# Eight-core macaron transformer: the attention between the two stacks rewritten with premultiplied weights, and the instruction orders of the stacks changed

## Chip, cores and metric

One Trainium2 chip, all eight cores, one launch. There is no traffic between the cores. The metric is the device time in microseconds (us) of the slowest core; lower is better. Engines: PE (TensorE), DVE (VectorE), ACT (ScalarE), POOL (GpSimd) and SP (SyncE, which issues the DMAs).

## What is computed

Four sequences of 512 tokens with 128 features. A six-layer stack F, a plain attention between, and F once more with the same weights:

```python
x = x + 0.5 * F(layernorm(x))
x = x + attn(layernorm(x))
x = x + 0.5 * F(layernorm(x))

def attn(x):                      # one head of 128, no mask, no scale
    k, q, v = x @ Wk.T, x @ Wq.T, x @ Wv.T
    ak = k @ Wa.T
    alpha = softmax(q @ ak.T)     # 512 x 512 in each sequence
    return alpha @ (v @ Wb.T)
```

A layer of F is a local attention (16 heads of 64, windows of 32, keys of the own and the preceding window, l2-normalised and rotated queries and keys) with residual, and a gated GELU block of width 341 with layer norm and residual. Both read a state in which half of the features is shifted by one token.

## The kernel before

**Work on a core.** Two cores have the same sequence. Each does all 512 tokens in the first stack and in the attention; in the second stack each keeps its own 352 tokens and the tokens that these still need. The columns of a core are 160 to 511 (`FREE` = 160, `OWN` = 352); a core that holds the first part of a sequence moves columns 0 to 351 there, by a blend with `role` after the attention. The state is kept turned, with features on partitions and tokens on columns (`X`, `Z`).

**Steps and units.** A stack has 12 steps (`STACK_STEPS`), two for each layer: in the first stack two chunks of 256 tokens, in the second 256 and then 224 tokens, and 128. A step has four units (`GROUPS`), each of four heads. For each unit PE projects keys and queries (`keys`, `queries`, six matmuls each, from high and low parts of weights and state), ACT squares them, POOL adds the squares, PE sums them by head (`lengths`), DVE and ACT find the inverse root (`clamp_lengths`, `guess_lengths`, `root_lengths`), PE spreads it (`spread_keys`), DVE rotates and normalises (`key_products`, `query_products`, `normalise_keys`, with POOL's `rotate_keys`, `rotate_queries`), PE makes the `scores`, DVE, POOL and ACT the softmax (`maxima`, `subtract_max`, `scale_scores`, `exponentials`, `sum_rows`, `normalise_probs`), DVE transposes it, ACT and DVE place it in a band (`place_own`, `place_past`), PE multiplies it with the values (`heads`), ACT saves it (`save_values`), and PE projects out (`project_heads`). The end of a step is the feed-forward: `residual`, `centre`, `variance`, `spread_rstd`, `affine`, `gates`, `ups`, `hide`, `down`, and `finish`, which sets `Z` (`z_done`). Then `next_input` and `low_input` make the split input `xs` of the next step but one. `split_weights` splits weights for the next layer on ACT and then on POOL.

**Orders.** Every engine runs one queue in order. Its order in a stack is a list written out by hand, `body(n, u, unit, step)`, with u = 4n; `emit` calls it for each n and leaves out the units outside the stack. `unit(scores, u - 1)` is thus the scores of the last unit of step n - 1. Only the cyclic order counts: a list shifted by a whole step is the same order.

**Between the stacks.** DVE sets `X` after the last `finish`. `layer_norm(1)` (PE), `square_state`, `guess_state` (ACT), `centre_state`, `scale_state` (DVE) normalise 2 x 256 columns. `attention()` then makes k, q, v, ak and u one after the other on PE, with copies out of PSUM between; four score tiles of 128 queries x 512 keys; all four maxima ahead of the first row sum on DVE; the transposes of all four tiles ahead of one copy of each block of keys on ACT; and one product of 4 x 512 columns. DVE adds it, blends with `role`, and `layer_norm(2)` follows, then `shift_in(12)` on ACT and `low_input(12)` on DVE, which set the input of the second stack's first projection.

**DMA.** SP loads the next layer's weights in the slots of `LOAD_IN_SLOT`, behind waits on `w_low` (even steps) or `z_done` (odd steps).

Of the kernel before, what the change touches and what calls it, by code (L numbers as in the profile page):

```python
# [27 lines left out]
P = 128  # L28
# [26 lines left out]
NORMS = 2 * CTL * GH  # L55
GELU_TABLES = "gelu_and_others"
# [98 lines left out]
def macaron(nc, x_t, w_qk, w_v, w_o, w_1, w_2, vec, rot, rot2, mask, ident, a_w, sel, spread_sel, roles, out):  # L155
    with ExitStack() as ctx:
# [3 lines left out]
        def sem(name):  # L160
# [64 lines left out]
        A_k, A_q, A_v, A_ak, A_u = (v_flat[:, i, :] for i in range(5))  # L225
        A_probs = v_flat[:, 5:9, :]
        A_probs_t = heads_out[:].rearrange("p i s -> p (i s)").rearrange("p (i s) -> p i s", s=S)
        N_centred, N_squares = v_flat[:, 9, :], v_flat[:, 10, :]
# [14 lines left out]
        chunk = lambda c: slice(CT * c, CT * (c + 1))  # L243

# [33 lines left out]
        x_updated, x_chosen = sem("x_updated"), sem("x_chosen")  # L278
        a_k, a_q, a_v, a_kd, a_qd, a_vd, a_ak, a_akd, a_u, a_ud = (
            sem("a_" + s) for s in ("k", "q", "v", "kd", "qd", "vd", "ak", "akd", "u", "ud"))  # L280
        a_scores, a_max, a_exp, a_sum, a_isum, a_norm, a_tr, a_trd, a_out = (
            sem("a_" + s) for s in ("scores", "max", "exp", "sum", "isum", "norm", "tr", "trd", "out"))
# [53 lines left out]
        def _(sp):  # L336
# [54 lines left out]
            def body(n, u, unit, step):  # L391

                unit(load_parts, u)

                unit(load_parts, u + 2)
                step(next_rotary, n)
                unit(load_parts, u + 3)
                unit(load_parts, u - 3)
# [3 lines left out]
            sp.wait_ge(x_updated, 2)  # L402
# [5 lines left out]
        def _(pe):  # L408
# [17 lines left out]

            def layer_norm(k):

                for c in range(2):
                    if k == 0:  # L430
                        pe.wait_ge(state_in[c], 16)
                    mm(psum[:, c, 0:CT], mean_w[:], X[:, chunk(c)], start=True, stop=True).then_inc(n_mean, 1)
                for c in range(2):
                    pe.wait_ge(n_squared, 2 * k + c + 1)
                    sum_by_token(p_var[c], N_squares[:, chunk(c)], CT).then_inc(n_var, 1)
                pe.wait_ge(consts_in, CONSTS)
                for c in range(2):
                    pe.wait_ge(n_rstd, 2 * k + c + 1)
                    spread_by_token(psum[:, 2 + c, 0:CT], ln_rows[:, CTL * c:CTL * (c + 1)], CT).then_inc(n_spread, 1)

            def attention():
                wk_, wq_, wv_, wa_, wb_ = (attn_w[:, i, :] for i in range(5))
                z = Z[:, 1:1 + S]
                mm(psum[:, 0, :], wk_, z, start=True, stop=True).then_inc(a_k, 1)
                mm(psum[:, 1, :], wq_, z, start=True, stop=True).then_inc(a_q, 1)
# [1077 lines left out]
```

## Time and profile before

| | |
|---|---|
| median of 3 runs | 983.97 us (979.88 to 1028.72) |
| the profiled execution's own time | 980.21 us |
| its span, slowest core (core 4) | 978.4 us |
| spans of the eight cores | 970.1 to 978.4 us |
| mean granted TensorE clock | 0.932 (core 4), 0.933 (core 5), 0.950 to 0.956 (the others) |
| instructions | 31430 |

The profile is of core 4. The first stack ends at about 512 us, the attention between takes from there to about 553 us, and the second stack the rest. The granted clock is a share of 2.4 GHz; 0.50 is the lower of TensorE's two levels, 1.2 GHz, and 1.00 the upper.

### The profile page before, as it was taken

The numbers are of one execution on the slowest core, as the hardware profiler recorded it, in microseconds if no ns is written. First come the engines' busy times: TensorE is split into PE (matmuls) and PEld (weight loads), VectorE is DVE, ScalarE is ACT, GpSimd is POOL, SyncE is SP. The second block draws the span as 40 slices with busy tenths as digits, with TensorE's granted clock in tenths as the row PEclk, the third lists the DMA queues.
The fourth block names the chain that finished last, engine by engine and source line by source line (L and its number), as shares of the span: only waits on it lengthen the run. The fifth ranks groups of instructions, "written<-read, shape, count | busy, mean of one in ns | idle before, by whom it ended". The sixth has DMA issues, their size and how long they took to land.

```text
span 978.4 us, 31430 instructions; the slowest of 8 cores (970.1 to 978.4 us)
## 1 busy us (share of the span) xinstructions
PE 877.9 (90%) x11774; PEld 700.0 (72%) x11774; DVE 758.2 (77%) x1877; ACT 723.5 (74%) x1753; POOL 603.2 (62%) x655
## 2 busy tenths in 40 slices
PE   5989999999999999999778889999988988989885
PEld 4767777777777777777654667788777777777764
DVE  4798888888888889889624387787887987978862
ACT  3487888787888887877843347887788888887874
POOL 7686766857758758668500266567665775677530
PEclk9999999999999999999877568888999999999995
DMA  8300200310120030020300020030020200400000
GB/s 239 105 3 2 88 25 2 81 32 2 28 85 1 3 110 3 2 92 12 118 0 1 1 89 2 3 110 3 30 82 3 87 25 2 132 3 2 2 2 8
DMA packets 17493, 39.60 MB, mean 40 GB/s; under 512 B 2112, under 2 KB 6208, under 8 KB 17216
## 3 DMA queue, kind: packets, MB, share of 16 engines
q1 hardware_dynamic: 17344, 37.60, 12.5%
q8 instruction: 96, 1.57, 0.7%
q14 instruction: 53, 0.43, 0.2%
HBM read 37.41 MB, written 0.18 MB: 38 GB/s over the span
## 4 chain that ended last, share of the span: by engine, by line
issue 44%; POOL 41%; ACT 5%; PE 5%; DVE 2%; DMA 1%; POOLq 0%; SPq 0%; ACTq 0%; DVEq 0%
POOL square_sums L1355 9%; POOL q_rotated L1396 8%; POOL k_rotated L1389 8%; POOL probs L1374 7%; POOL wqk_split L1344 5%; POOL probs L1381 3%; POOL wv_split L1344 2%; ACT band L849 1%; DMA wv<-w_v_dram 1%; ACT squares L855 1%; DVE q_terms L1141 1%; ACT band L833 1%; PE psum L525 1%; PE psum L599 1%; PE psum L561 1%
## 5 line engine op out<-in xcount | busy, mean ns | idle before, releaser
L1355 POOL TENSOR_TENSOR square_sums<-squares 128x256 f32<-128x256 f32 (+2 forms) x192 | 122.3, 647 | 204.7 <-ACT squares L855 203.0
L1374 POOL TENSOR_TENSOR probs<-probs,inv_norm 128x512 f32<-128x512 f32 (+1 forms) x96 | 91.8, 956 | 88.1 <-DVE probs L1129 87.6
L479 PE MATMUL psum<-xs,wqk_split 128*128 128x256 f32 (+2 forms) x384 | 128.4, 334 | 4.2 <-ACT xs L789 3.4
L1141 DVE SCALAR_TENSOR_TENSOR q_terms<-psum,vecs,rotary 128x512 f32<-128x512 f32 (+2 forms) x192 | 118.9, 661 | 14.6 <-ACT squares L855 8.1
L1141 DVE SCALAR_TENSOR_TENSOR k_terms<-psum,vecs,rotary 128x512 f32<-128x512 f32 (+2 forms) x192 | 119.0, 660 | 13.5 <-ACT squares L855 13.2
L1172 DVE SCALAR_TENSOR_TENSOR khat<-k_rotated,head_slot,psum 128x512 f32<-128x512 f32 (+2 forms) x192 | 118.5, 657 | 12.7 <-PE psum L536 12.2
L833 ACT ACTIVATE band<-probs_t 32x256 f32<-32x256 f32 (+1 forms) x288 | 109.3, 380 | 19.0 <-DVE probs_t L1107 14.6
L855 ACT ACTIVATE squares<-psum 128x512 f32<-128x512 f32 (+2 forms) x192 | 96.7, 528 | 31.7 <-PE psum L482 30.1
L1381 POOL TENSOR_TENSOR probs<-probs,inv_sum 128x512 f32<-128x512 f32 (+1 forms) x96 | 89.8, 936 | 48.5 <-DVE inv_sum L1098 48.4
L482 PE MATMUL psum<-xs,wqk_split 128*128 128x256 f32 (+2 forms) x384 | 114.0, 297 | 4.8 <-DVE xs L1059 3.3
L525 PEld LDWEIGHTS psum<-head_sel,square_sums 128*128 128x128 f32 (+1 forms) x672 | 90.6, 196 | 37.4 <-issue 17.6
L586 PE MATMUL psum<-band,V 128*64 128x128 f32 (+2 forms) x1344 | 109.5, 297 | 7.5 <-ACT band L849 6.1
L525 PE MATMUL psum<-head_sel,square_sums 128*128 128x4 f32 (+1 forms) x672 | 98.5, 256 | 16.4 <-POOL square_sums L1355 10.9
L480 PE MATMUL psum<-xs,wqk_split 128*128 128x256 f32 (+2 forms) x384 | 112.1, 292 | 0.0
L849 ACT ACTIVATE band<-probs_t 32x256 f32<-32x256 f32 (+1 forms) x288 | 109.6, 381 | 3.3
L1396 POOL TENSOR_TENSOR q_rotated<-q_terms 128x512 f32<-128x512 f32 (+2 forms) x96 | 106.7, 1111 | 3.8 <-DVE q_terms L1141 3.8
L1389 POOL TENSOR_TENSOR k_rotated<-k_terms 128x512 f32<-128x512 f32 (+2 forms) x96 | 107.5, 1120 | 2.4 <-DVE k_terms L1141 2.4
L561 PE MATMUL psum<-khat,q_rotated 64*32 64x128 f32 x5216 | 104.0, 286 | 0.0
L599 PE MATMUL psum<-heads_out,wo 128*128 128x256 f32 (+2 forms) x384 | 98.8, 384 | 2.2 <-ACT heads_out L808 1.4
L586 PEld LDWEIGHTS psum<-band,V 128*64 128x64 f32 x1344 | 80.8, 142 | 21.2 <-ACT band L849 17.3
L561 PEld LDWEIGHTS psum<-khat,q_rotated 64*32 64x32 f32 x5216 | 76.7, 109 | 18.9 <-issue 16.4
L479 PEld LDWEIGHTS psum<-xs,wqk_split 128*128 128x128 f32 x384 | 78.2, 204 | 16.1 <-issue 14.3
(135 smaller groups left out, 1910.9 us busy)
## 6 DMA issues: line engine op xcount, KB each, us to landing
wqk<-w_qk_dram SPq DMA_DIRECT2D x48, 256.0 KB, 4.9
wv<-w_v_dram SPq DMA_DIRECT2D x12, 512.0 KB, 6.3
wo<-w_o_dram SPq DMA_DIRECT2D x12, 512.0 KB, 8.1
w<-w_dram SPq DMA_DIRECT2D x12, 341.0 KB, 3.4
w<-w_dram SPq DMA_DIRECT2D x12, 192.0 KB, 4.8
rotary<-rot_dram SPq DMA_DIRECT2D x2, 1024.0 KB, 12.4
rotary<-rot_dram SPq DMA_DIRECT2D x1, 2048.0 KB, 7.7
V<-mask_dram SPq DMA_DIRECT2D x1, 768.0 KB, 11.4
```

What stands on the lines that cost most here:

```text
L479: mm(out, high, xs[:, 0, 0:TOK[n]], start=True, stop=False)
L525: last = mm(pL[0:m, 1 - a, j, :], square_sums[:, 1 - a, P * j:P * j + m], head_sel[:, 0:GH], start=True, stop=True)
L561: last = mm(bank.rearrange("p (i j s) -> p i j s", i=2, s=2 * WIN)[:, :, j, :], q_rotated[rows, w % 2, ab, WIN * i:WIN * (i + 1)], khat[ro ...
L586: last = mm(p_heads[rows_out[hh], pair, P * j:P * j + wide], V[:, m % 3, j, feats[hh]], band[:, j, 2 * pair + hh, 0:wide], start=(j == 0 a ...
L833: last = run(band[rows, 0:nj, :, WIN * q:WIN * (q + 1)].rearrange("p j h t -> p h j t"), by_head(w)[rows, :, 0:nj, 1, :], ACT.Copy)
L849: last = run(band[WIN * (q - 1):WIN * q, 0:nj, :, WIN * q:WIN * (q + 1)].rearrange("p j h t -> p h j t"), by_head(w)[rows, :, 0:nj, 0, :], ...
L1141: last = v.scalar_tensor_tensor(out=dst[:, half::2, 0:TOK[n]], in0=src[:, half, 0:TOK[n]].unsqueeze(1).to_broadcast([P, 2, TOK[n]]), scala ...
L1355: tt(square_sums[:, qk, 0:t], squares[:, qk, 0, 0:t], squares[:, qk, 1, 0:t], ALU.add).then_inc(sq_added, 1)
L1374: tt(by_head, by_head, inv.unsqueeze(3).to_broadcast([P, GH, tl, 2 * WIN]), ALU.mult).then_inc(scaled, 1)
L1381: tt(probs[:, 0:used, :], probs[:, 0:used, :], inv_sum[:, 0:used].unsqueeze(2).to_broadcast([P, used, 2 * WIN]), ALU.mult).then_inc(normed, 1)
L1389: tt(k_rotated[:, :, 0:t], k_terms[:, 0::2, 0:t], k_terms[:, 1::2, 0:t], ALU.add).then_inc(k_rot, 1)
L1396: tt(q_rotated[:, w % 2, :, 0:t], q_terms[:, 0::2, 0:t], q_terms[:, 1::2, 0:t], ALU.add).then_inc(q_rot, 1)
```

## The change

**Attention.** While the last feed-forward of the first stack drains, PE turns four weights by the identity (`turn_weights`), multiplies Wa with Wq and Wv with Wb (`pair_weights`), and joins the first with Wk (`join_weights`): one 128 x 128 matrix M for q and k together, and one for v and u. ACT and DVE copy them out of PSUM, between the parts of the layer norm. Then q' = zM, u = z(WvWb), and the scores are q'z. DVE blends q' with `role` as it copies it (`choose_queries`) and blends `X` while PE and ACT are at work (`choose_state`), so only the columns 128 to 511 are needed as queries: three tiles (`QUERY_TILES`), not four. The row sum comes from the accumulator of the exponential; each tile is normalised, transposed, copied and multiplied by itself.

**Layer norm after it.** It covers columns 128 to 511, in parts of 256 and 128 (`LN_PARTS`); `shift_in(12)` waits for the first part alone, and step 13 for the second. On ACT `guess_part(2, 1)` comes after `shift_in(12)`, on DVE `root_part(2, 1)` and `scale_part(2, 1)` come ahead of the second stack, and on PE `spread_of(2, 1)`. DVE's update of `X` is made in two halves.

**Orders.** All five lists are new. Taken cyclically, each differs from the old one in few places, named in the prediction; no unit or step is added or left out. The DMA order has the load of `wo` ahead of the last two `wqk` parts.

```diff
+QUERY_TILES = TILES - 1
+QUERIES = S - QUERY_TILES * P
+LN_PARTS = [[(0, CT), (CT, S - CT)]] * 2 + [[(QUERIES, CT), (QUERIES + CT, S - QUERIES - CT)]]
...
 @block.tensor
             def layer_norm(k):
 
+                if k:
+                    turn_weights()
...
+                    mean_of(k, c)
+                if k:
+                    pair_weights()
                 for c in range(2):
+                    variance_of(k, c)
+                if k:
+                    join_weights()
...
+            def turn_weights():
+
+                pe.wait_ge(late_in, LATE)
+                pe.wait_ge(o_saved, GROUPS * STACK_STEPS)
+                for i, which in enumerate((WK, WQ, WV, WA)):
+                    last = mm(psum[:, 5, P * i:P * (i + 1)], attn_w[:, which, :], identity[:], start=True, stop=True)
+                last.then_inc(w_turned, 1)
...
             def attention():
...
+                pe.wait_ge(w_joined_kept, 1)
+                for c in range(2):
+                    pe.wait_ge(n_done, 3 + c)
+                    mm(p_q[:, chunk(c)], A_pairs[:, 2 * P:3 * P], z[:, chunk(c)], start=True, stop=True).then_inc(a_q, 1)
                 for j in range(TILES):
-                    last = mm(psum[:, 4, P * j:P * (j + 1)], A_v[:, P * j:P * (j + 1)], wb_, start=True, stop=True)
+                    last = mm(p_u[:, P * j:P * (j + 1)], z[:, P * j:P * (j + 1)], A_pairs[:, P:2 * P], start=True, stop=True)
                 last.then_inc(a_u, 1)
...
                 pe.wait_ge(a_qd, 1)
...
+                for i in range(QUERY_TILES):
+                    mm(psum[:, 1 + i, :], A_q[:, QUERIES + P * i:QUERIES + P * (i + 1)], z, start=True, stop=True)\
+                        .then_inc(a_scores, 1)
...
+                turn_probs(0)
+                turn_probs(1)
+                attend(0)
+                turn_probs(2)
+                attend(1)
+                attend(2)
+                pe.wait_ge(x_added, 1)
+                mean_of(2, 0)
+                pe.wait_ge(x_added, 2)
+                mean_of(2, 1)
+                variance_of(2, 0)
+                spread_of(2, 0)
+                variance_of(2, 1)
+                spread_of(2, 1)
...
 @block.scalar
+                def exponentials(i):
                     act.wait_ge(a_max, i + 1)
...
+                    run(A_probs[:, i, :], psum[:, 1 + i, :], ACT.Exp, bias=row_max[:, i:i + 1],
+                        accum_out=row_sum[:, i:i + 1]).then_inc(a_exp, 1)
...
+            square_part(2, 0)
+            guess_part(2, 0)
+            square_part(2, 1)
             act.wait_ge(late_in, LATE)
-            act.wait_ge(n_done, 6)
+            act.wait_ge(n_done, 5)
             shift_in(STACK_STEPS)
+            guess_part(2, 1)
             emit(body, 1)
...
 @block.vector
+            def choose_queries():
+
+                dve.wait_ge(late_in, LATE)
+                dve.wait_ge(a_q, 2)
+                v.tensor_scalar(N_spare[:, 0:OWN], psum[:, 0, 0:OWN], role[:, 1:2], None, ALU.mult).then_inc(a_qm, 1)
+                v.tensor_copy(A_q[:, QUERIES:FREE], psum[:, 0, QUERIES:FREE])
+                dve.wait_ge(a_qm, 1)
+                v.scalar_tensor_tensor(out=A_q[:, FREE:S], in0=psum[:, 0, FREE:S], scalar=role[:, 0:1], in1=N_spare[:, 0:OWN],
+                                       op0=ALU.mult, op1=ALU.add).then_inc(a_qd, 1)
...
+                choose_queries()
+                maximum(0)
+                maximum(1)
+                normalise(0)
+                maximum(2)
+                normalise(1)
+                normalise(2)
+                choose_state()
+                dve.wait_ge(x_chosen, 1)
+                add_result(0)
+                centre_part(2, 0)
+                add_result(1)
+                centre_part(2, 1)
+                root_part(2, 0)
+                scale_part(2, 0)
...
```

The lists themselves, each as one period from the same unit, with the lines that moved (a common line is where they meet again; u is the step's first unit):

```
PE    before: keys 0, project_heads -4, queries 0, ... lengths 0, scores -1, keys 1, queries 1, spread_keys 0
      after:  keys 0, queries 0, project_heads -4, ... lengths 0, keys 1, scores -1, spread_keys 0, queries 1
      before: spread_keys 1, project_heads -2, queries 2      after: spread_keys 1, queries 2, project_heads -2
      before: variance, keys 3, queries 3, some_values        after: variance, some_values, keys 3, queries 3
DVE   before: place_own -3, subtract_max -2, key_products 0, normalise_keys -1, sum_rows -2
      after:  subtract_max -2, place_own -3, normalise_keys -1, key_products 0, sum_rows -2
      before: maxima -1, root_lengths 0                       after: root_lengths 0, maxima -1
      before: residual, query_products 2, clamp_lengths 2     after: residual, clamp_lengths 2, ... query_products 2
      before: normalise_keys 2, root_variances, ... scale_by_rstd
      after:  root_variances, subtract_max 1, normalise_keys 2, scale_by_rstd
      before: finish, root_lengths 3, transpose_probs 1       after: transpose_probs 1, finish, root_lengths 3
ACT   before: split_weights, affine, exponentials 1, gates    after: exponentials 1, affine, gates, save_values 0, ... split_weights
      before: guess_lengths 0, save_values -3, place_own -2, place_past -2, square_keys 1
      after:  save_values -3, split_weights 0, guess_lengths 0, square_keys 1, place_own -2, place_past -2
POOL  before: add_key_squares 0, scale_scores -2, rotate_queries -1, add_query_squares 0
      after:  rotate_queries -1, ..., scale_scores -2, add_key_squares 0, split_weights -1, add_query_squares 0
```

## Rows read from the trace of the kernel before

**Rows 1.** The page: busy time, share and instructions of each engine.

```profile
PE 877.9 (90%) x11774; PEld 700.0 (72%) x11774; DVE 758.2 (77%) x1877; ACT 723.5 (74%) x1753; POOL 603.2 (62%) x655
```

**Rows 2.** Windows: length, busy PE, PEld, DVE, ACT, POOL; clock, DMA share, GB/s.

```profile
272.06:349.70 77.64, 73.90 (x1097) 59.16 (x1095) 67.51 (x151) 64.01 (x147) 55.09 (x54) 1.00 0.13 44
...
512.00:552.00 40.00, 29.82 (x104) 18.35 (x104) 17.04 (x43) 11.12 (x27) 0.00 (x0) 0.75 0.00 1
...
688.44:753.00 64.56, 58.08 (x846) 47.31 (x844) 54.17 (x152) 53.66 (x141) 43.49 (x54) 0.99 0.15 43
621.05:688.44 67.39, 65.55 (x846) 54.55 (x844) 54.31 (x153) 54.00 (x141) 43.54 (x54) 0.81 0.15 42
```

**Rows 3.** Timeline of DVE, `finish` of two steps one layer apart: start, duration.

```profile
321.67 0.49 DVE L1253 SCALAR_TENSOR_TENSOR Z<-psum,vecs,Z_mid 128x256 f32<-128x256 f32 x1 [0.86 <-PE psum L668]
...
399.33 0.49 DVE L1253 SCALAR_TENSOR_TENSOR Z<-psum,vecs,Z_mid 128x256 f32<-128x256 f32 x1 [0.86 <-PE psum L668]
```

**Rows 4.** Timeline between the stacks: start, duration, instruction, [idle before, releaser].

```profile
512.37 0.69 DVE L1313 SCALAR_TENSOR_TENSOR X<-Z,X 128x512 f32<-128x512 f32 x1
...
518.77 2.07 PE L444 MATMUL psum<-Z,attn_w 128*128 128x512 f32 x2 [0.51 <-DVE Z L1035]
...
524.96 1.15 PE L451 MATMUL psum<-attn_w,V 128*128 128x128 f32 x8
...
525.94 3.60 PE L457 MATMUL psum<-V 128*128 128x512 f32 x8
...
529.58 0.69 DVE L1079 TENSOR_REDUCE row_max<-psum 128x1 f32<-128x512 f32 x1 [0.17 <-PE psum L457]
530.19 0.68 DVE L1082 TENSOR_REDUCE row_sum<-V 128x1 f32<-128x512 f32 x1
530.30 0.69 ACT L764 ACTIVATE V<-psum,row_max 128x512 f32<-128x512 f32 x1 [0.17 <-DVE row_max L1079]
...
531.10 0.48 DVE L1086 TENSOR_SCALAR V<-V,inv_sum 128x512 f32<-128x512 f32 x1
...
531.73 5.21 PE L462 MATMUL psum<-identity,V 128*128 128x128 f32 x32 [2.19 <-DVE V L1086]
...
536.98 2.06 ACT L767 ACTIVATE heads_out<-psum 128x512 f32<-128x512 f32 x4 [5.98 <-PE psum L462]
537.62 4.49 PE L467 MATMUL psum<-heads_out,V 128*128 128x512 f32 x8 [0.69 <-ACT heads_out L767]
...
543.38 0.58 DVE L1324 SCALAR_TENSOR_TENSOR X<-X,role,V 128x352 f32<-128x352 f32 x1
544.02 1.73 PE L432 MATMUL psum<-X,mean_w 128*128 128x256 f32 x4 [1.91 <-DVE X L1324]
...
548.22 2.04 PE L423 MATMUL psum<-identity,ln_rows 128*128 128x128 f32 x8 [0.42 <-DVE ln_rows L1010]
...
550.30 0.42 DVE L1035 TENSOR_TENSOR Z<-V,psum 128x256 f32<-128x256 f32 x1 [0.43 <-PE psum L423]
550.81 0.42 ACT L782 ACTIVATE xs<-Z 64x256 fp32r<-64x256 f32 x1 [2.49 <-DVE Z L1035]
...
553.14 0.58 PE L482 MATMUL psum<-xs,wqk_split 128*128 128x256 f32 x1 [0.19 <-DVE xs L1059]
```

**Rows 5.** Timelines of PE and ACT inside steps of the first stack.

```profile
290.64 0.61 PE L525 MATMUL psum<-head_sel,square_sums 128*128 128x4 f32 x4 [0.42 <-POOL square_sums L1355]
...
301.63 0.64 PE L536 MATMUL psum<-identity,inv_norm 128*32 128x128 f32 x16 [0.22 <-DVE inv_norm L1208]
...
316.18 0.49 ACT L913 ACTIVATE ln_aff<-ln_out,vecs 128x256 f32<-128x256 f32 x1
```

**Rows 6.** PE in four-microsecond windows: length, busy, granted clock, DMA share.

```profile
518.00:522.00 4.00, 3.49 (x6) 0.50 0.02 4
```

**Rows 7.** PE in one window of core 4 and of core 6.

```profile
590.00:640.00 50.00, 48.33 (x600) 0.81 0.02 3
...
590.00:640.00 50.00, 44.57 (x622) 1.00 0.13 39
```

More of the change, by code:

```diff
@@ L672, in body @@
             def body(n, u, unit, step):
+                unit(some_values, u - 4, 0)
+                unit(heads, u - 7)
+                unit(lengths, u - 4)
+                unit(keys, u - 3)
+                unit(scores, u - 5)
+                unit(spread_keys, u - 4)
+                unit(queries, u - 3)
+                unit(some_values, u - 4, 1)
+                unit(heads, u - 6)
+                unit(lengths, u - 3)
+                unit(project_heads, u - 7)
+                unit(keys, u - 2)
@@ new lines, in body @@
+                unit(scores, u - 4)
+                unit(spread_keys, u - 3)
+                unit(queries, u - 2)
+                unit(project_heads, u - 6)
+                unit(heads, u - 5)
+                unit(some_values, u - 3, 0)
+                unit(project_heads, u - 5)
+                unit(lengths, u - 2)
+                step(centre, n - 2)
+                unit(scores, u - 3)
+                unit(spread_keys, u - 2)
+                step(variance, n - 2)
+                unit(some_values, u - 3, 1)
@@ L674, in body @@
+                unit(keys, u - 1)
+                unit(queries, u - 1)
+                step(spread_rstd, n - 2)
+                unit(heads, u - 4)
+                unit(lengths, u - 1)
+                step(gates, n - 2)
+                step(ups, n - 2)
+                step(down, n - 2)
+                unit(scores, u - 2)
                 unit(spread_keys, u - 1)
                 unit(keys, u)
+                unit(queries, u)
                 unit(project_heads, u - 4)
-                unit(queries, u)
@@ L705, in body @@
-                step(spread_rstd, n - 1)
-                unit(heads, u)
-                unit(lengths, u + 3)
-                step(gates, n - 1)
-                step(ups, n - 1)
-                step(down, n - 1)
-                unit(scores, u + 2)
             layer_norm(0)
@@ L755, in attention @@
[L755 to L767 removed]
+                    guess_part(k, c)
@@ L1256, in body @@
             def body(n, u, unit, step):
-                unit(key_products, u - 1)
                 unit(sum_rows, u - 3)
```

331 lines of the change are left out of this document (165 added, 166 removed).

## The prediction

> **What bounds the kernel now.** I read the page's totals first, then windows by stage, then the timeline between the stacks, then two or three spots inside a step. The totals put PE at 90% of the span, ahead of DVE at 77% and ACT at 74% [rows 1]. That is a mean over stages with different limits. In one layer of the first stack, 77.64 us, PE is busy for 73.90 and DVE for 67.51, at the full clock: PE's queue is the limit, and at most 3.7 us per layer is wait. In a layer of the second stack, 64.56 us, PE is busy for 58.08 of them: 6.5 us of wait. Between the stacks PE is busy for 29.82 of 40 us, DVE for 17, ACT for 11 and POOL not at all, at a mean clock of 0.75 [rows 2]. There nothing is full. That stage is one chain of dependent instructions, PE to ACT or DVE and back, and its length is the sum of its links. A layer repeats to the hundredth, 399.33 - 321.67 = 77.66 us [rows 3], so a change of order inside a step is multiplied by 24 steps, and the chain between the stacks is paid once.
>
> The chain runs from 512.37, where DVE updates X, to 553.14, the first projection that needs the low part of the new input [rows 4]: 40.8 us. The sum below is made against the profiled execution's own 980.2 us (span 978.4), which is 3.8 under the median of the runs and 0.3 over their lowest.
>
> **The attention, link by link (against rows 4).**
> *To the scores.* Before, X at 512.37 gives the first weight product at 518.77 and the first score at 525.94. The layer norm of the first 6.4 us stays; the half-wide X update lets the mean start about 0.3 us earlier, and the four turning products, which are like those of L451 (1.15 us for four), are queued on PE ahead of it and take 0.1 of that back. Pairing and joining are three products of 128 columns, beside the square and the guess on other engines; the two copies on ACT and the one on DVE (at most 0.6 us each) fall into waits there. If that cover were gone they would cost about 1.5 us. Then five dependent weight products (7.2 us from 518.77 to 525.94) become q' in two halves and u in four. PE's clock is 0.50 there [rows 6]; a 512-column product takes 1.7 to 2.1 us at that level (L444) and the four of L451 take 2.3 us, doubled from 1.15. The first half of q' does not wait for the second half of z and starts 0.9 us before 518.77; q' ends at about 519.6 and u at 521.7. The copy with `role` on DVE takes two 352-column operations (0.4 to 0.6 each, L1324) and a small one, 1.2 us, beside u. Scores start at 521.7: 4.2 us saved.
> *Softmax.* Before, 525.94 to 535.5 for the last normalised tile: four maxima first, then 1.31 us per tile, of which the row sum is 0.68 (L1082) and the scaling 0.48 (L1086). After: three score products, 0.9 us each at the upper clock (3.60 for four, L457), 1.7 at the lower; I take one at the lower and two at the upper, so 525.2. The row sum is gone from DVE; the accumulator on the exponential is not in the trace, its price lies between nothing and the 0.68 of the sum it replaces, and I take 0.2, nearer to nothing because the 0.69 of the exponential is a single pass already. Two such are off the chain. Maxima of 0.69, exponentials of 0.69 and 0.7 for reciprocal and scaling put the tiles at 526.0, 527.4 and 528.3.
> *Transposes and product.* Before, the 16 transposes wait for the last tile, the copies start at 536.98, the product at 537.62, and the sum into X comes at 542.15. After: 1.2 us for each tile's transposes (5.21 less its waits, for four), 0.6 for its copy, 1.1 for its product; PE alternates between them, so tile 1's product ends at 532.1 and tile 2's at 533.2. The add of 256 columns at 532.2 replaces the one at 542.15: 9.9 us saved up to here.
> *Blend.* The two blends (0.40 and 0.58, L1324) stood between add and mean. They now run at 528.3 to 529.4 on DVE, which then waits. The mean starts behind tile 2's product at 533.2, against 544.02: 10.8 us saved.
> *Layer norm and input.* Before, 544.02 to 550.81 for both halves and 553.14 for the projection. After, only the part of 256 columns stands ahead of the input, some 0.85 us less; but the second part's guess on ACT comes behind `shift_in`, its root on DVE behind that, and PE's `spread_of(2, 1)` stands ahead of the whole second stack, as `scale_part(2, 1)` stands ahead of `low_input` on DVE. Behind that waiting spread every projection is queued. Guess 0.5, root 0.6, spread 0.5 and scale 0.25 from the end of `shift_in`: 1.8 us where before `low_input` followed at once. Net, 0.9 lost, and the mean's own links are at 0.50 clock either way (L423, 2.04 us for eight). The projection comes at about 543 instead of 553.14.
>
> That is 10 us; with PE at the upper clock in the layer norm it is 12. Bounds 8 and 13, taken 11.
>
> **The orders.** I counted which operations changed places and looked at the row that each touches.
> *Gain.* PE waits 0.42 us for POOL's squares in `lengths` [rows 5]. POOL now rotates the last queries before, in idle time, and POOL's sum comes perhaps 0.4 earlier. ACT runs exponentials and `affine` (316.18) without the weight split of 0.6 in front of them in every other step. `clamp_lengths` no longer stands behind 1.3 us of `query_products`, and a transposition of 0.7 leaves the path from `finish` to `low_input`.
> *Loss.* `spread_keys(0)` is now ahead of `queries(1)` on PE, and needs DVE's root; `queries(1)` and all behind it wait for it. Before, that wait was hidden behind `queries(1)`; the wait for the same root in the next unit is 0.22 [rows 5]. I find about 0.5 us, which cancels the gain at `lengths`. `normalise_keys(2)` (1.3 us on DVE) is now ahead of `scale_by_rstd`, 0.6 later, while ACT has 1.4 us of other work before `affine`. The earlier GELU meets `hide`, which also waits for PE's `ups`.
> *Loads.* The load of `wo` moves ahead of two `wqk` parts, which then wait for `z_done` of an earlier step. They are needed a step later, with some 40 us of slack; I cost it at nothing. If they came late the price would be a split at a time, 1.3 us on POOL.
> In sum 0.1 us per step gained, 2 us in 24, with bounds of -12 and +13 us from half a microsecond per step either way.
>
> 980.2 - 11 - 2 = 967; the median lay somewhat above the profiled run, and I put the forecast at **968 us**.
>
> **The rivals.**
> *The new orders fill PE's waits.* The two stacks hold 6 x (3.7 + 6.5) = 61 us of wait [rows 2]. A quarter, 0.6 us per step, gives 15 us and 954. For it: `clamp_lengths`, the split and the transposition all leave places just ahead of a wait. Against it: each goes from one queue to a chain that PE's full queue holds.
> *PE waits for its own spread (slower).* `spread_keys(0)` ahead of `queries(1)`, with place and price: if the root comes 1.1 us after the scores are done (transposition 0.7 and the three root operations 0.5) and nothing gives it back, 24 x 1.1 = 26 us are lost, less 13: 993. It makes the kernel slower than before from 0.54 us per step on. Against it: DVE has the root ahead of the maxima now.
> *The clock level of 0.81 spreads.* Cores 4 and 5 ran at 0.81 from about 530 to 690, core 6 at 1.00 [rows 7]. A layer of the second stack takes 67.39 us at 0.81 and 64.56 at 1.00 [rows 2], 2.8 more. If the shorter pause makes the level hold on the slowest core for four layers more, 11 us are lost: 979. The Trainium skill (TensorE: Matmul & The Clock Gate, Part 1) describes such a level: a limiter takes a whole die to 13/16 of the clock once a third core of it runs dense matmuls, and holds it while the load lasts. By that rule every layer of the second stack would be slow and the time would be the rival's. The trace agrees with the ratio, 0.81, but two cores of a die had it and it ended under full load, so I give it little.
> *The chain shrinks by half only.* PE is at 0.50 through scores, transposes and layer norm (five products of 512 columns' worth at +0.85 and the small ones), or the tile-wise order makes PE, ACT and DVE hand over singly: 5 us, not 11: 973 to 974. This is also the case in which the change does less than it says.
>
> **Chances.** Forecast 0.55, orders fill 0.15, spread wait 0.08, clock 0.12, half a chain 0.10. Range 955 to 982: down to the first rival's value but for its own tail, up past the clock's; above it lies most of the spread rival, and what lies outside is under 0.2. Two per cent, which is about what a measurement of this kernel tells from no change, is 964 and 1004. Faster by more: the first rival and 0.10 of the forecast's own spread, 0.25. Slower by more: half of the spread rival, 0.04. Within: 0.71.
>
> **What would show it.** The chain from X's update to the first low projection is 28 to 33 us instead of 40.8; the scores start 9 to 10 us after it. The gap between the last transposition and the first product shrinks to tile-wise waits. The layers keep 77.7 and 64.6 us within 0.6. PE's wait at `lengths` is gone and one at `spread_keys(0)` has come. Wrong if a layer moves by more than 1 us, or if the chain is longer than 35.

## The result, and the profile after

The changed kernel takes **957.72 us** (median of 4 runs, 954.86 to 984.97), the one before took 981.92 us beside it (median of 4, 979.75 to 1028.72). The ratio is 0.9751 with a 95% interval of 0.9704 to 0.9798, so 19.8 to 29.1 us are gained. One of the four runs of either kernel (984.97 and 1028.72 us) was in a slower state, with a lower clock on the cores of a die; the ratios here and below leave such runs out. The forecast was 968 us, range 955 to 982. The time lies in the range, but near its lower end and not at the forecast: the attention gave about 13 us where 11 were forecast, and the orders some 15 us where 2 were.

The profiled execution took 958.06 us, its span on the slowest core was 956.3. Its totals answer to [rows 1].

```profile
PE 857.0 (90%) x11786; PEld 689.9 (72%) x11786; DVE 756.9 (79%) x1874; ACT 726.9 (76%) x1754; POOL 604.4 (63%) x655
```

PE's share is 90% as before. The total says nothing of where 22 us went; the windows do. Three stretches of core 1 (length, busy time of PE, PEld, DVE, ACT and POOL, granted clock, DMA share, GB/s): a layer of the first stack, the stretch from the last `finish` to the first low projection, a layer of the second stack.

```profile
279.92:356.18 76.26, 73.15 (x1094) 58.71 (x1092) 67.59 (x151) 64.45 (x146) 55.29 (x54) 1.00 0.11 37
504.38:531.25 26.87, 19.35 (x118) 15.31 (x116) 14.10 (x44) 9.71 (x28) 0.00 (x0) 0.90 0.00 1
668.35:731.72 63.37, 57.67 (x846) 47.10 (x844) 55.14 (x152) 54.27 (x141) 43.44 (x54) 1.00 0.13 44
```

Against [rows 2], a layer went from 77.64 to 76.26 us and from 64.56 to 63.37: 1.4 and 1.2 us, six times each. DVE's busy time is the same (67.51 and 67.59). PE's idle time, which is length less busy time, fell from 3.74 to 3.11 us in the first stack's layer. In the second's it fell by most of what was gained, from 6.71 us (64.56 less 57.85) to 5.67 (63.32 less 57.65) on core 3, at a clock of 1.00 in both. In the first stack only 0.6 of the 1.4 us is waiting that went; the other 0.75 is PE's busy time, 73.15 for 73.90, though its matmuls are the same. The ends of matmuls are modelled in the profile, and whether this part is shorter work or waits hidden in it stays open. Core 6, whose clock was not held at 0.81 before, gives the split of the whole: from the first `finish` to the last of the first stack 422.19 to 413.95 us (8.2 less), from there to the first low projection 39.81 to 27.25 (12.6 less), from there to the end 420.24 to 416.85 (3.4 less); ahead of the first `finish` it lost 0.4. The 3.4 is less than six times 1.2, since this core's second stack had a step of 35.04 us at a lower clock where the steps in its place on cores 4, 5 and 7 took 31.3. With the 3.8 us of that step it would be 7.2.

Between the stacks on core 1, answering to [rows 4] (timeline: start, duration, engine, line, tiles, and the idle time before it with its releaser):

```profile
504.90 0.76 DVE L1452 SCALAR_TENSOR_TENSOR X<-Z,X 128x256 f32<-128x256 f32 x2
...
510.28 1.10 PE L497 MATMUL psum<-Z,V 128*128 128x256 f32 x4 [0.16 <-DVE Z L1128]
511.23 1.05 PE L499 MATMUL psum<-V,Z 128*128 128x128 f32 x8
512.76 2.84 PE L503 MATMUL psum<-Z,V 128*128 128x512 f32 x6 [0.48 <-DVE V L1191]
...
515.23 0.20 ACT L840 ACTIVATION_READ_ACCUMULATOR V<-psum,row_max 128x1 f32 x1
...
518.38 1.06 PE L517 MATMUL psum<-heads_out,V 128*128 128x128 f32 x8
...
522.08 0.60 PE L435 MATMUL psum<-X,mean_w 128*128 128x256 f32 x2
...
527.97 0.26 ACT L798 ACTIVATE ln_log<-psum,eps 128x1 f32<-128x1 f32 x1
...
529.11 0.79 PE L429 MATMUL psum<-identity,ln_rows 128*128 128x128 f32 x2 [2.62 <-DVE ln_rows L1100]
...
531.25 0.58 PE L547 MATMUL psum<-xs,wqk_split 128*128 128x256 f32 x1 [0.92 <-DVE xs L1163]
```

The chain from X's update to the first low projection is 26.35 us; it was 40.77. Read it in three links. From X to the scores: 7.86 against 13.57. From the scores to the mean: 9.32 against 18.08. From the mean to the low projection: 9.17 against 9.12, with PE idle for 2.62 us ahead of the second part's spread. The rows of before are of core 4; on core 6 before, the same three links took 12.87, 17.87 and 8.55, after 7.86, 9.32 and 9.55. Core 4's clock before was 0.81 over most of the second link, as this window of it shows, of the kernel before (length, busy PE, clock, DMA share, GB/s):

```profile
534.00:538.00 4.00, 3.31 (x20) 0.81 0.00 0
```

Inside a step of the first stack the place to look at is the first of PE's waits. Core 6 after, its step from 279.16 on, PE:

```profile
286.45 0.61 PE L590 MATMUL psum<-head_sel,square_sums 128*128 128x4 f32 x4 [0.21 <-POOL square_sums L1488]
...
289.12 0.64 PE L601 MATMUL psum<-identity,inv_norm 128*32 128x128 f32 x16
...
291.81 1.20 PE L651 MATMUL psum<-band,V 128*64 128x160 f32 x16 [0.45 <-ACT band L935]
292.94 1.05 PE L590 MATMUL psum<-head_sel,square_sums 128*128 128x4 f32 x8
...
297.07 0.64 PE L601 MATMUL psum<-identity,inv_norm 128*32 128x128 f32 x16
```

The second row is `spread_keys(0)` in its new place, and it has no idle time: the wait that the prediction put there did not come. The two waits of [rows 5], 0.42 for POOL's squares and 0.22 for the root, are 0.21 and nothing. A new one has come, 0.45 us for the band that ACT places.

### The profile page after: what moved, and what is told of

It is laid out like the page before. It is cut to its first block, busy times and chain, and to the rows that moved or that the text cites. A ratio compares the mean times of both kernels' runs of the same rounds, so it can differ in the third digit from the quotient of the medians.

```text
span 956.3 us, 31453 instructions; the slowest of 8 cores (945.7 to 956.3 us)
## 1 busy us (share of the span) xinstructions
PE 857.0 (90%) x11786; PEld 689.9 (72%) x11786; DVE 756.9 (79%) x1874; ACT 726.9 (76%) x1754; POOL 604.4 (63%) x655
## 4 chain that ended last, share of the span: by engine, by line
POOL 29%; issue 29%; PE 21%; ACT 13%; DVE 5%; DMA 1%; SPq 0%; POOLq 0%; DVEq 0%; ACTq 0%
POOL square_sums L1488 8%; POOL q_rotated L1529 6%; POOL k_rotated L1522 5%; POOL wqk_split L1477 5%; ACT band L935 4%; PE psum L706 4%; PE psum L733 3%; POOL probs L1514 3%; POOL probs L1507 3%; PE psum L590 3%; ACT squares L941 3%; PE psum L601 2%; PE psum L626 2%; DMA wv<-w_v_dram 1%; ACT band L919 1%
## 5 line engine op out<-in xcount | busy, mean ns | idle before, releaser
L544 PE MATMUL psum<-xs,wqk_split 128*128 128x256 f32 (+2 forms) x384 | 124.3, 324 | 2.4 <-ACT xs L875 1.6
L941 ACT ACTIVATE squares<-psum 128x512 f32<-128x512 f32 (+2 forms) x192 | 99.3, 530 | 34.7 <-PE psum L547 31.4
L547 PE MATMUL psum<-xs,wqk_split 128*128 128x256 f32 (+2 forms) x384 | 113.9, 297 | 2.7 <-DVE xs L1163 2.4
L545 PE MATMUL psum<-xs,wqk_split 128*128 128x256 f32 (+2 forms) x384 | 112.2, 292 | 0.0
L590 PEld LDWEIGHTS psum<-head_sel,square_sums 128*128 128x128 f32 (+1 forms) x672 | 88.3, 192 | 29.2 <-issue 13.4
L590 PE MATMUL psum<-head_sel,square_sums 128*128 128x4 f32 (+1 forms) x672 | 95.0, 253 | 11.3 <-POOL square_sums L1488 8.1
L626 PE MATMUL psum<-khat,q_rotated 64*32 64x128 f32 x5216 | 101.1, 278 | 1.1 <-POOL q_rotated L1529 0.8
L626 PEld LDWEIGHTS psum<-khat,q_rotated 64*32 64x32 f32 x5216 | 74.6, 107 | 19.9 <-issue 16.3
```

The lines of the kernel that those rows point to most:

```text
L544: mm(out, high, xs[:, 0, 0:TOK[n]], start=True, stop=False)
L590: last = mm(pL[0:m, 1 - a, j, :], square_sums[:, 1 - a, P * j:P * j + m], head_sel[:, 0:GH], start=True, stop=True)
L626: last = mm(bank.rearrange("p (i j s) -> p i j s", i=2, s=2 * WIN)[:, :, j, :], q_rotated[rows, w % 2, ab, WIN * i:WIN * (i + 1)], khat[ro ...
L941: run(squares[:, qk, :, 0:TOK[w // GROUPS]], bank[:, :, 0:TOK[w // GROUPS]], ACT.Square).then_inc(squared, 1)
```

## The experiments

**One half each.** `middle_only` is the changed kernel with the five orders of before, so only the attention is new; `orders_only` is the kernel before with the five new orders. Both swap whole `body` lists and nothing else.

> The new attention with all five old order lists. The forecast's theory (attention worth 11 us, orders 2): about 969. The theory read from the trace after (between the stacks 12.5 to 14.5 us, first stack 7.9, second about 2.5): 980 less 13 is 967, the layers of the first stack at 77.65 us as before, so the orders make the remaining 9 us. If the new orders only pay with the new attention, the layers stay at 77.65 here and in the next kernel too.

> The five new order lists with the old attention. The forecast's theory: 978, layers of the first stack within 0.2 us per step of 77.65. The theory from the trace after: a layer of 76.26 us in the first stack, 970 to 972 in all, and the stretch between the stacks unchanged at about 40 us from the last finish to the first low projection.

`middle_only`: 965.93 to 971.49 us, ratio 0.9862 (0.9811 to 0.9912), which is 8.7 to 18.6 us. `orders_only`: 962.51 to 967.91 us, ratio 0.9804 (0.9750 to 0.9858), 14 to 25 us, which is below both of the times that were expected. Neither half alone is clear of two per cent. The two windows below are of `middle_only`, core 2: a layer of the first stack, and the stretch between the stacks, which took 40.01 us on this core before.

```profile
324.12:401.79 77.67, 74.08 (x1094) 59.25 (x1092) 67.51 (x151) 64.04 (x146) 55.11 (x54) 1.00 0.13 36
514.12:541.37 27.25, 19.74 (x119) 15.71 (x117) 14.10 (x44) 9.68 (x28) 0.00 (x0) 0.88 0.00 1
```

and of `orders_only`, core 0, a layer of each stack:

```profile
279.02:355.23 76.21, 73.23 (x1094) 58.80 (x1092) 67.62 (x150) 64.20 (x146) 55.28 (x54) 1.00 0.13 37
736.34:799.66 63.32, 57.57 (x846) 47.10 (x845) 54.81 (x153) 54.11 (x141) 43.43 (x54) 1.00 0.13 44
```

The attention acts on the stretch alone (12.8 us) and the orders on the layers alone. The layers of before are unchanged in the first, those of after are all there in the second, whose stretch between the stacks took 40.07 us on the same core. By these lengths the halves don't help each other. The whole times can't show it: the two gains add up to some 33 us where the change as a whole gave 24, with intervals 10 us wide.

**Which order.** Six kernels put one engine's order back into the changed kernel, or one or two engines' new order into the kernel before. A step's length is the distance of two `finish` rows; it repeats to 0.05 us from step to step, and to 0.1 between cores. All distances are from layers at full clock.

> The changed kernel with PE's old list alone. If PE's own order (keys 1 ahead of scores, spread_keys ahead of queries) fills the waits: a layer of the first stack goes back most of the way, to above 77.2 us. If the forecast's view holds, in which spread_keys 0 ahead of queries 1 costs 0.5 us per step: the layer gets shorter than 76.26, towards 75.5. If PE's order is indifferent and the gain lies on DVE, ACT and POOL: 76.3 within 0.2.

> The changed kernel with DVE's old list alone. If the gain is DVE's (clamp_lengths ahead of the query products, normalise_keys ahead of key_products, the transposition ahead of finish): a layer above 77.2 us. If it is mostly ACT's and POOL's: below 76.6.

> The kernel before with the changed kernel's order of work on DVE alone; the attention between the stacks and the other four orders stay. Two readings. If each engine's order brings its own share, the share of DVE's is what its old order costs in the changed kernel, 0.87 us in each step of the first stack (39.48 and 38.50 there against 38.58 and 37.64): steps of about 38.0 and 37.9 us and a span near 960. If the orders only work together (a root brought forward on DVE is worth nothing while PE asks for it late), the steps stay at 38.8 us within 0.4, and the span at 970 to 985. I hold the second: DVE's old order and PE's old order, each put back alone, cost more together than the whole change of orders gained.

> The kernel before with the changed kernel's order on PE alone: spread_keys(0) stands ahead of queries(1), and DVE still forms the root behind a transposition and a row maximum that waits for the scores. The prediction's rival expects PE to wait about 1.1 us there, so steps of 39.9 us and a span near 1000. The prediction's own step expects 0.5 us of wait: steps of about 39.2. If the root were early enough with DVE's old order too, there would be no wait and steps of 38 us or less. From the run with DVE's old order in the changed kernel, where this wait was 1.29 us, I expect 1.2 to 1.4 us of it and steps of 38.5 to 39.6.

> The kernel before with the changed kernel's orders on PE and DVE together; ACT, POOL and the loads keep theirs. Alone, PE's order gave steps of 39.13 and 39.01 us and DVE's 38.93 and 38.84, neither less than the 38.88 and 38.77 of before. If the gain lies in the pair (PE asks for the root earlier, DVE has it earlier), the steps are 38.6 and 37.6 us, a layer of the second stack 63.3, and the span 951 to 962. If ACT's and POOL's orders carry a share (POOL's sums of squares at lengths, the heads' band on ACT), the pair gives only part of it: a layer of the first stack between 76.3 and 77.6 us.

> The changed kernel with the order of before on ACT alone. In it the split of the weights stands ahead of affine, square_keys behind place_past, and the exponentials of a step's end later. The prediction gave ACT's order a part of 0.1 us per step. If that holds, the steps grow by 0.1 us or less. If PE's new order needs the heads' band as early as ACT's new order sets it, PE waits 0.5 to 1.5 us for ACT's band and a layer of the first stack takes 77.0 us or more instead of 76.2. I give the second two chances in three, as PE's waits for ACT's band are the largest ones left in a layer of the changed kernel (1.4 us).

```
                                     first stack         second stack
                                     two steps   layer   layer
before                               38.88 38.78 77.66   64.56
changed                              38.56 37.62 76.18   63.31
old_tensor  changed, PE old          39.81 38.76 78.57   65.02
old_vector  changed, DVE old         39.48 38.50 77.98   65.33
old_scalar  changed, ACT old         38.91 38.54 77.45   64.09
new_tensor  before, PE new           39.14 39.00 78.14   65.05
new_vector  before, DVE new          38.92 38.83 77.75   64.20
pair        before, PE and DVE new   38.91 38.71 77.62   64.19
```

The times of the single runs (old_tensor 987.22, old_vector 977.74, old_scalar 960.02, new_tensor 986.33, new_vector 974.80, pair 988.03 us) scatter more than these lengths, as they carry the clock dips told of at the end.

In the first stack no order alone brings anything: PE's costs 0.5 us a layer, DVE's 0.1, the pair brings 0.04. Put back alone, each takes away most of the gain or more: PE's 2.4 us a layer, DVE's 1.8, ACT's 1.3. For the pair two readings were written down, 76.2 us and 76.3 to 77.6; it took 77.62, and the reading that the gain lies in PE's and DVE's orders fell. In the second stack it is otherwise: DVE's order alone and the pair each bring 0.4 us of the 1.25.

The timeline of PE shows what each missed. `new_tensor`, core 0, step from 284.23 on:

```profile
291.96 0.61 PE L525 MATMUL psum<-head_sel,square_sums 128*128 128x4 f32 x4 [0.41 <-POOL square_sums L1355]
...
295.99 0.64 PE L536 MATMUL psum<-identity,inv_norm 128*32 128x128 f32 x16 [1.29 <-DVE inv_norm L1208]
```

This is the rival of the prediction, with its place and nearly its price: 1.29 us of wait at `spread_keys(0)` in every step, because DVE has a transposition and a row maximum ahead of the root. Yet the steps are only 0.2 to 0.3 us longer. Most of the 1 us that comes back can be read: the later waits of this step before, 0.32 and 0.22, are gone, and PE's busy time in a layer is 73.1 us for 73.9 (0.4 a step). `old_vector` shows the same 1.29 us. With DVE's new order, in the changed kernel and in `pair`, the root is formed ahead of the maximum and the wait is gone. So DVE's order removes the wait that PE's order brings; it is a condition, not a gain.

`old_tensor` has another wait, for ACT's band, where the changed kernel has 0.45 us of it (core 3, step from 286.04 on):

```profile
299.76 1.20 PE L651 MATMUL psum<-band,V 128*64 128x160 f32 x16 [1.41 <-ACT band L935]
```

Where ACT's part lies is told by `old_scalar` (core 3, step from 280.98 on) in two timelines, PE's and ACT's:

```profile
295.15 1.20 PE L590 MATMUL psum<-head_sel,square_sums 128*128 128x4 f32 x8 [0.32 <-POOL square_sums L1488]
...
299.58 0.64 PE L601 MATMUL psum<-identity,inv_norm 128*32 128x128 f32 x16 [0.22 <-DVE inv_norm L1346]
```

```profile
293.61 1.09 ACT L941 ACTIVATE squares<-psum 128x512 f32<-128x512 f32 x2
```

and the changed kernel, core 6, step from 279.16 on:

```profile
288.28 0.58 ACT L941 ACTIVATE squares<-psum 128x512 f32<-128x512 f32 x1
...
291.79 0.60 ACT L941 ACTIVATE squares<-psum 128x512 f32<-128x512 f32 x1
```

ACT squares the keys of unit 1 ahead of the band of the unit before, at 9.1 us of the step, and has only the squares of the queries left when the band is done. With the old order both squares come behind it, and the second of them is done 0.5 us later. POOL's sum waits for it, PE's `lengths(1)` waits 0.32 us for the sum, and `spread_keys(1)` 0.22 for the root. These are the waits of before. The `pair` has them too (0.32 and 0.23). `spread_keys(1)` starts at 17.91 us of the step in the changed kernel and at 18.60 in `old_scalar`: 0.7 of the 0.9 us that this step lost. The size was as expected, 77.0 us or more, but not the cause: PE's waits for ACT's band, 0.24 and 0.23 us in this step, are together what the changed kernel has in one. That the list does this is shown. That it is this one operation in it is read from the timeline; it was not tried alone, nor was the moved copy of the heads' sums or the split of the weights. ACT's new order alone was not run, nor POOL's, nor the loads'.

**Single operations of the prediction.** In the changed kernel, one line of DVE's or of PE's list is put back:

```
u_clamp (DVE)                        u_spread (PE)
 unit(sum_rows, u)                    unit(keys, u - 3)
 step(residual, n - 1)                unit(scores, u - 5)
+unit(query_products, u + 2)         +unit(queries, u - 3)
 unit(clamp_lengths, u + 2)           unit(spread_keys, u - 4)
 ...                                 -unit(queries, u - 3)
 unit(maxima, u + 1)
-unit(query_products, u + 2)
```

> The changed kernel, with the one operation query_products(2) on DVE put back ahead of clamp_lengths(2). The products take 1.4 us. In the changed kernel the clamp ends at 303.6, the root at 305.2 and PE's spread_keys(2) starts at 305.6 without a wait. With the products first the root comes at about 306.2. If the root is what counts, PE waits 0.5 to 1.0 us at spread_keys(2), and every step is longer by 0.3 to 1.0 us: odd steps 38.0 to 38.6 us instead of 37.64, the span 955 to 970 instead of 946 to 956. If PE has enough other work and the wait is given back, the steps stay within 0.1 us.

> The changed kernel, with the one operation queries(1) on PE put back ahead of spread_keys(0). The prediction says that the new place costs about 0.5 us per step, a wait for DVE's root; then the old place gives steps shorter by up to 0.5 us, 37.1 and 38.1. The trace of the changed kernel shows no wait there; then nothing is to be had, and the normalised keys come 0.7 us later to DVE: steps the same within 0.1, or up to 0.5 us longer. I hold the second.

`u_clamp`: steps of 38.58 and 37.75 us, a layer of 76.33 (0.15 more), 63.78 in the second stack (0.47 more). In whole time it is nevertheless below the changed kernel, 950.65 us in its one run, with spans of 944.3 to 948.9: none of its eight cores has one of the slow steps of 35 us told of at the end, and seven of eight have them in the changed kernel. With one run it isn't shown that this line keeps them away. The expected wait at `spread_keys(2)` is not in its timeline: the clamp is worth 0.1 us a step in the first stack and a quarter in the second, less than I gave it. `u_spread`: 955.77 us in its one run, steps of 38.55 and 37.61, the same as changed, and 63.54 in the second stack (0.23 more). The place of `spread_keys(0)` ahead of `queries(1)` costs nothing and saves nothing in the first stack, where the prediction had a loss of 0.5 us per step.

**PE's clock between the stacks.** Products whose results nobody reads are added in the kernel before:

```
 def layer_norm(k):
+    if k == 1: fill(4)      # products of 128 columns with the identity
     mean products
+    if k == 1: fill(2)
     sums of squares
+    if k == 1: fill(1)
     spread of 1/deviation
```

> The kernel before, with seven products of 128 columns whose results nobody reads added on PE inside the layer norm between the stacks: four ahead of the mean's, two behind it, one behind the sums of squares. The changed kernel has its turning, pairing and joining products in those places. In the kernel before PE's clock was 0.50 from 518 to 522 us and the five weight products took 7.2 us from the first to the scores; in the changed kernel it was 1.00 and q' took 1.10. If it is the extra work that keeps the clock up, the clock here is 1.00 through the weight products, they take 4.6 to 5.2 us, and the stretch from the last finish to the first low projection is 37.3 to 38.3 us instead of 39.8 to 41.3. If the clock has another cause, it falls to 0.50 as before and the stretch is the same or 0.5 us longer.

Time 976.23 us in its one run. Core 2, PE's windows (length, busy, clock, DMA share, GB/s) and three rows of its timeline:

```profile
511.58:548.68 37.10, 27.18 (x121) 0.90 0.00 1
518.00:522.00 4.00, 3.89 (x11) 1.00 0.00 0
```

```profile
516.46 1.13 PE L423 MATMUL psum<-identity,ln_rows 128*128 128x128 f32 x8 [0.50 <-DVE ln_rows L1024]
518.11 1.12 PE L459 MATMUL psum<-Z,attn_w 128*128 128x512 f32 x2 [0.52 <-DVE Z L1049]
...
522.63 3.60 PE L472 MATMUL psum<-V 128*128 128x512 f32 x8
```

Where [rows 6] have a clock of 0.50, it is 1.00 here. The weight products take 4.5 us to the scores where they took 7.2 [rows 4], and the spread 1.13 where the same core had 2.04. The stretch is 37.10 us, a little below the 37.3 to 38.3 expected; the same core took 40.01 before, and all eight cores here take 37.1. So 2.9 us of gain come from added work alone, which does nothing but fill PE's pauses. It also splits the gain from X to the scores on this core, 13.05 us before, 10.53 here and 7.86 in the changed kernel: about half can be had by the clock with the old products. The clock of 1.00 there has its cause in this work, and the changed kernel's turning, pairing and joining products stand in the same places.

**The second part taken forward.** In the changed kernel, on PE the second part's variance is taken ahead of the first part's spread, on ACT its guess ahead of `shift_in`:

```
 variance_of(2, 0)              square_part(2, 1)
+variance_of(2, 1)             +guess_part(2, 1)
 spread_of(2, 0)                wait for the late loads
-variance_of(2, 1)              shift_in(STACK_STEPS)
 spread_of(2, 1)               -guess_part(2, 1)
```

> The changed kernel, with the layer norm's second part taken forward: on PE variance_of(2, 1) stands ahead of spread_of(2, 0), on ACT guess_part(2, 1) ahead of shift_in. In the changed kernel the guess is at 527.97, the root at 528.50, the spread at 529.11 behind 2.62 us of idle PE, and the low projection at 531.25. If that spread is what the second stack's first projections wait for, the low projection comes 1.0 to 1.8 us earlier, 25.1 to 25.9 us behind the last finish instead of 26.9, and the time falls by as much: 0.998 to 0.999 of the changed kernel, 0.973 to 0.974 of the one before. If the low part of the input, behind ACT's shift_in, is what ends the wait, it comes at most 0.3 us earlier, or later where the guess delays shift_in by 0.3.

951.96 us (median of 6, 947.85 to 956.07); ratio to the kernel before 0.9717 (0.9680 to 0.9755). Core 2, PE:

```profile
526.88 0.80 PE L429 MATMUL psum<-identity,ln_rows 128*128 128x128 f32 x2 [0.98 <-DVE ln_rows L1100]
...
529.03 0.58 PE L547 MATMUL psum<-xs,wqk_split 128*128 128x256 f32 x1 [0.44 <-DVE xs L1163]
```

PE's idle time ahead of the spread is 0.98 us instead of 2.62, and the low projection comes 24.89 us behind the last `finish` (504.14) where the same core of the changed kernel had 27.25: 2.4 us less, 1.3 to 2.4 over the eight cores. On this core half a microsecond of it is a spread at the upper clock, 0.71 for 1.22. The shorter stretch is shown by the trace. That the kernel as a whole is faster than the changed one is not shown: the intervals of the two ratios, 0.9680 to 0.9755 and 0.9704 to 0.9798, overlap.

## Why the prediction was right or wrong

**The attention: mechanism right, size short.** The term was 11 us with bounds of 8 and 13. Six cores gained 12.6 to 13.1 us in the stretch, cores 4 and 5, which ran at 0.81 before, 14.6 and 15.0. The sum was worked out on core 4's rows, so on its own core the gain lies above the upper bound. Link by link on core 6: to the scores 5.0 us gained (forecast 4.2), from there to the mean 8.6 (forecast 6.6), to the low projection 1.0 lost (0 to 1.0 over the cores; forecast 0.9 lost, by the guess, root and spread that stand ahead of the second stack; the row with 2.62 us of idle is this). The first link was short because q' and u were costed at a clock of 0.50. They ran at 1.00 (1.10 and 1.05 us); with the clock right, "with PE at the upper clock in the layer norm it is 12" was the better of the two numbers in the text. The second link was the larger miss. The last tile is normalised 5.5 us behind the first score where the text had 6.6, 0.7 of it because the three score products took 2.84 us, all at the upper clock, and not 3.5. From there to the mean it is 3.8 us for 4.9; a tile's transposes took 1.06 us and its product too (L517), costed at 1.2 and 1.1 from rows of core 4 at 0.81, and the rest of this stays open. The accumulator's read is 0.20 us, the value that I took between 0 and 0.68. The chain of 26.35 us is below the 28 to 33 that the text gave, and the scores start 7.86 us behind X, not 9 to 10.

**The orders: the term of 2 us was the step that failed.** The orders alone gave a ratio of 0.9804, 14 to 25 us, and in the layers 1.4 and 1.25 us each, about 15 in all. The text said itself that it would be wrong if a layer moved by more than 1 us. Three things in it were mis-sized. First the loss of 0.5 us at `spread_keys(0)`, which cancelled the gain at `lengths`, isn't there: PE has no wait there in the changed kernel and `u_spread` moves no step of the first stack. The root was ahead of the maximum on DVE, as the text said in its rival, and it should have gone into the sum. Second, the gain at `lengths` was counted once. It is half gone (0.42 to 0.21), while the waits at `lengths(1)` (0.32) and for the root behind it (0.22) are gone whole; they come back with ACT's old order, and 0.45 for ACT's band stands there new. The squares of the next keys, moved ahead of the band, weren't on the list that I costed. Third, edits were summed one by one, each against the timeline of before. The table shows that this can't be done here: in the first stack the orders of PE, DVE and the two together bring 0.04 us or less and ACT's, put back, costs 1.3. My reading, not shown as such, is that a wait that PE no longer makes in one place is made in the next, until the last of the engines is ahead as well. And the text looked for gains in waits alone, while half of the first stack's gain shows as less busy time of PE, whose cause stays open.

**The rivals.** What came about is nearest to the first, the new orders fill PE's waits: 15 us and 954, with 0.15. Its size, 0.6 us per step, is what was measured (1.48 and 1.25 us per layer of two steps are 0.7 and 0.6), though as idle time of PE only 0.3 and 0.5 of it show. PE's wait for its own spread has the right place and price, 1.29 us, but its condition, DVE's root behind the maximum, does not hold in the changed kernel; and where it holds, 1 of the 1.29 us is given back, so even then the rival's 26 us would have been 6, as `new_tensor` shows. The clock level of 0.81 didn't spread, it was absent: core 4 of the changed kernel in the window of [rows 7]:

```profile
590.00:640.00 50.00, 46.17 (x686) 1.00 0.17 55
```

By the Trainium skill (TensorE: Matmul & The Clock Gate, Part 1), a limiter takes a whole die to 13/16 while dense matmuls run on three of its cores; here all eight cores run them in both kernels, and the level showed on two cores before and on none after. The trace agrees with the ratio, not with a whole die that is held while the load lasts. No core of the twelve other kernels' profiles had the level either, so it belongs to that one execution of the kernel before, and the change can't be said to have removed it. Half a chain is refuted by the stretch.

The range held because it reached to the first rival, not because the sum was right; that the time fell inside is luck as far as the orders' term goes. The terms as measured in undisturbed stretches are 13 + 15 = 28 us; the whole change gave 24 (20 to 29). On core 6, 24 us as well, the one step at a lower clock in the second stack, 3.8 us, is the difference. That it is so in the times of the slowest cores is not shown.

## What to carry to other kernels

When several engines' hand-written orders are laid anew together, cost the set and not the moves: take the changed list of every engine, lay it along the timeline of before from one step's end to the next, and follow PE's waits until none comes back. This way of forecasting is advice and was not tried here. A list that brings nothing alone may be what the others need. In a chain of short dependent products, count on the clock: work put into PE's pauses can be worth more than it costs (seven idle products, 2.9 us). Watch the slowest core's clock too: a kernel with slightly longer steps and no slow one can be as fast as a kernel with shorter steps. And a small second part that stands ahead of everything that follows should have its first links issued before the first part's last.

## What the hardware showed that was not expected

- With seven more products of 128 columns in the pauses of the layer norm the granted clock stood at 1.00 from 511 to 538 us; without them it had been 0.50 for at least four of these. Two passes over 512 columns took 1.12 us (L459) where they had taken 2.07 [rows 4].
- The granted clock also falls inside a stack, where PE is nearly always busy. In the second stack of the changed kernel core 1 had it in two steps (35.17 and 35.10 us instead of 31.3). PE waited 1.02 us for ACT's band at 643.83, and was busy for 1.98 of the 3 us from 642 to 645, at a clock of 1.00; then the clock fell, and stayed at 0.50 through five microseconds in which PE was never idle. Windows of core 1 (length, busy time of PE, PEld, DVE, ACT and POOL, clock, DMA share, GB/s):

```profile
643.00:648.00 5.00, 4.17 (x29) 3.90 (x30) 4.58 (x14) 3.26 (x9) 4.30 (x6) 0.73 0.02 5
648.00:653.00 5.00, 5.00 (x55) 3.78 (x54) 2.79 (x9) 3.99 (x10) 2.97 (x5) 0.50 0.00 0
653.00:658.00 5.00, 4.86 (x31) 3.92 (x30) 1.41 (x6) 1.55 (x4) 1.48 (x3) 0.74 0.00 0
```

  Of the others, core 4 had none and the six others had one such step each (34.94 to 35.06 us); the seven spans are 945.7 to 948.9 us against its 956.3. Core 1 also lost 2 to 4 us against them in the first two steps of the second stack. So in a kernel timed by its slowest core 7 to 8 us hang on such stretches, which is more than most of the edits studied here; what starts them stays open. `u_clamp`, one line away from the changed kernel, had no step of 35 us on any core in its one run.
- Adding up a row in the exponential's pass costs ACT an instruction of its own, ACTIVATION_READ_ACCUMULATOR, 0.20 us for each tile.
